# The first two pairs of a three-layer interaction kernel: rotations, loads and 32-row products arranged anew

## The diff under test

The constants and waits below belong together. Layer 0 of period 0 has 4 rotations per pair instead of 5, and a 32-row visit in period 0 adds the rest for both pairs. The first pair's four rotations, made by TensorE, are copied by ScalarE from PSUM to x0rot (keep_turn), so their loads are dropped. The second pair's first four rotations are no longer made by TensorE but loaded, ahead of the first pair's others, and ScalarE copies that pair's x0 to PSUM. The host lays x0 out with its rows twice, and the copy in DRAM is gone. The sum of w0 and its transpose moves from VectorE to GpSimd, and w0j arrives in place.

```diff
-A0 = 5
+A0 = 4
...
-TURNS = [4, 5]
-TURN_BUF = [[0, 1, 2, 0], [1, 2, 0, 1, 0]]
-
-PICK = [(0, 1), (2, 3), (4,)]
+TURN_BUF = [0, 1, 2, 0]
+TURNS = len(TURN_BUF)
+
+PICK = [(0, 1), (2, 3)]
...
+            landed = n * (times - 1 if slot == 0 and max(rots) < TURNS else times)
+            if w.u is not None or landed:
+                yield g, landed if w.u is None else w.u * (n * 2 * PER_TRIP // NX) + landed
...
-        twice = nc.dram_tensor("x0_twice", (2 * M, N), f32).ap()
...
-                window = twice[Q * a0 + q:Q * a0 + q + M, bass.ds(p * PAIRW, PAIRW)]
+                window = xt[Q * a0 + q:Q * a0 + q + M, bass.ds(p * PAIRW, PAIRW)]
...
+            def load_early(a):
+
+                for q in range(Q):
+                    sp.dma_start(x0rot[M * q:M * q + M, 1, a, :],
+                                 xt[Q * a + q:Q * a + q + M, bass.ds(PAIRW, PAIRW)]
+                                 ).then_inc(x_landed[1][a // 2] if a % 2 else early_landed[a // 2], 16)
+
+            def load_w1(rots):
+                sp.dma_start(w_sb[1][:, rots], w1[:, rots]).then_inc(w12_landed[1], 16)
 
             load_rep(sp, 0, 0, range(2))
-            make_twice(0)
             load_rep(sp, 1, 1, range(2))
-            wait_twice(0)
-            for g in (2, 0):
-                load_group(sp, 0, 0, g, range(2))
-            make_twice(1)
-            sp.dma_start(w_sb[1][:], w1).then_inc(w12_landed[1], 16)
-            for g in (1, 3, 4):
-                load_group(sp, 0, 0, g, range(2))
-            wait_twice(1)
-            for g in range(len(LOADS)):
-                load_group(sp, 1, 1, g, range(2) if g < 3 else range(Q))
-            make_twice(2)
+            load_early(0)
+            load_joint(0)
+            for a in (1, 2):
+                load_early(a)
+            load_w1(slice(0, 4))
+            load_early(3)
+            for g in (2, 3):
+                load_group(sp, 0, 0, g)
+            load_w1(slice(4, A))
+            load_group(sp, 0, 0, 4)
+            for g in (2, 3, 4):
+                load_group(sp, 1, 1, g)
             sp.dma_start(w_sb[2][:], w2).then_inc(w12_landed[2], 16)
-            make_twice(3)
-            sp.wait_ge(wj_zeroed, 1)
-            for j in range(4):
-                for blk in range(2):
-                    at = 32 * j + 16 * blk
-                    sp.dma_start(wj_sb[at:at + 16, :, K * blk:K * blk + K], w0j).then_inc(wj_landed, 16)
+            sp.wait_ge(zj_ready, 1)
             load_joint(1)
             sp.wait_ge(xk0_ready[0], 1)
             load_rep(sp, 2, 0)
...
-            nc.gpsimd.tensor_tensor(zv[:, 2, 0, :], x0rot[:, 0, A0 - 1, :], x0rep[:, 0, :], ALU.mult).then_inc(unit4_made, 1)
+            pool.wait_ge(spread_made, 5)
+            pool.wait_ge(wj_landed, 16)
+            nc.gpsimd.tensor_tensor(wj_sb[:, 0, :], wj_sb[:, 0, :], wj_sb[:, 1, :], ALU.add).then_inc(wj_summed, 1)
+            pool.wait_ge(wj_summed, 1)
+            pool.wait_ge(xj_landed, 64)
+            nc.gpsimd.tensor_tensor(zj[0:64], xj[0:64, 0, :], xj[0:64, 1, :], ALU.mult).then_inc(zj_ready, 1)
+            pool.wait_ge(zj_ready, 1)
...
+                        if w.tc == 0 and c < 2:
+                            if k == 3:
+                                pool.wait_ge(turns_kept, 2 * (a0 + na))
+                            else:
+                                pool.wait_ge(early_landed[c], 64)
...
             def first_unit(p, a):
-                z = 3 * p + a // 2
-                dve.wait_ge(rep_landed[p], 16 * Q)
-                dve.wait_ge(turned, sum(TURNS[:p]) + a + 1)
-                x = turn_buf[TURN_BUF[p][a]][:, :]
-                if a % 2 == 0 and z >= NZV:
-                    dve.wait_ge(zv_used, z + 1 - NZV)
-                i = nc.vector.tensor_tensor(zv[:, z % NZV, a % 2, :], x, x0rep[:, p, :], ALU.mult)
-                i.then_inc(half_made if a % 2 == 0 and a < A0 - 1 else zv_ready, 1)
+                z = 2 * p + a // 2
+                out = zv[:, z % NZV, a % 2, :]
+                if p == 0:
+                    dve.wait_ge(rep_landed[0], 16 * Q)
+                    dve.wait_ge(turned, a + 1)
+                    x = turn_buf[TURN_BUF[a]]
+                    nc.vector.tensor_tensor(out[:, 0:BLK], x[:, 0:BLK], x0rep[:, 0, 0:BLK], ALU.mult).then_inc(block0_read, 1)
+                    if a < TURNS - 1:
+                        dve.wait_ge(turns_kept, 2 * a + 1)
+                    i = nc.vector.tensor_tensor(out[:, BLK:PAIRW], x[:, BLK:PAIRW], x0rep[:, 0, BLK:PAIRW], ALU.mult)
+                else:
+                    dve.wait_ge(p1_x0_ready, 1)
+                    dve.wait_ge(x_landed[1][a // 2] if a % 2 else early_landed[a // 2], 64)
+                    if a % 2 == 0 and z >= NZV:
+                        dve.wait_ge(zv_used, z + 1 - NZV)
+                    i = nc.vector.tensor_tensor(out, x0rot[:, 1, a, :], last_two[:, :], ALU.mult)
+                i.then_inc(half_made if a % 2 == 0 else zv_ready, 1)
 
             def first_period():
-                w = When(0)
-                first_unit(0, 0)
-                dve.wait_ge(w0_landed, 64)
-                nc.vector.tensor_tensor(w0_sb[:], w0_sb[:], w0t_sb[:], ALU.add).then_inc(w0_summed, 1)
-                first_unit(0, 1)
-                first_unit(0, 2)
-                first_unit(0, 3)
-                first_unit(1, 0)
-                first_unit(1, 1)
-                sum_over_d(w, 0)
-                for a in range(2, A0):
-                    first_unit(1, a)
+                for p in range(2):
+                    for a in range(A0):
+                        first_unit(p, a)
                 for k in (3, 4, 5):
-                    stage(w, k)
+                    stage(When(0), k)
...
+            def keep_turn(a):
+
+                act.wait_ge(turned, a + 1)
+                if a == TURNS - 1:
+                    unit_made(act, 0, a)
+                for blk in (1, 0):
+                    if blk == 0:
+                        act.wait_ge(block0_read, a + 1)
+                    nc.scalar.copy(x0rot[:, 0, a, BLK * blk:BLK * blk + BLK],
+                                   turn_buf[TURN_BUF[a]][:, BLK * blk:BLK * blk + BLK]).then_inc(turns_kept, 1)
+
             def first_period():
 
-                act.wait_ge(zv_ready, FIRST_CHUNKS0 - 1)
-                act.wait_ge(unit4_made, 1)
-                act.sem_inc(zv_ready, 1)
+                w = When(0)
+                for a in range(TURNS - 1):
+                    keep_turn(a)
+                act.wait_ge(rep_landed[1], 16 * Q)
+                act.wait_ge(turns_kept, 2 * 3)
+                unit_made(act, 0, 2)
+                for blk in range(2):
+                    last = nc.scalar.copy(last_two[:, BLK * blk:BLK * blk + BLK], x0rep[:, 1, BLK * blk:BLK * blk + BLK])
+                last.then_inc(p1_x0_ready, 1)
+                keep_turn(TURNS - 1)
                 act.sem_inc(xk0_ready[0], 1)
-                relu(When(0), 0)
-                act.wait_ge(xk1_ready, 1)
+                act.wait_ge(p1_x0_ready, 1)
+                act.sem_inc(xk0_ready[0], 1)
+                relu(w, 0)
+                act.wait_ge(spread_done, 1)
                 for blk in range(2):
-                    last = nc.scalar.copy(half1[:, 0, BLK * blk:BLK * blk + BLK], last_two[:, BLK * blk:BLK * blk + BLK])
+                    last = nc.scalar.copy(half1[:, 0, BLK * blk:BLK * blk + BLK], xk0[0][:, BLK * blk:BLK * blk + BLK])
                 last.then_inc(half1_ready, 1)
-                act.wait_ge(twice_made[1], 32)
-                for g in range(3):
-                    load_group(act, 1, 1, g, range(2, Q))
-                act.wait_ge(zv_ready, 2 * FIRST_CHUNKS0)
-                act.sem_inc(xk0_ready[0], 1)
-                rest(When(0))
+                unit_made(act, 1, 3)
+                fill_xk1(w, 3)
+                rest(w)
...
+                    outs = {0: (acc[acc_of(w, 0)][:, :], False, True), 1: (acc[acc_of(w, 2)][:, :], True, False)}
...
+            def turn(a):
+
+                pe.wait_ge(rep_landed[0], 16 * Q)
+                buf = TURN_BUF[a]
+                users = [n for n in range(a) if TURN_BUF[n] == buf]
                 if users:
-                    unit_made(pe, *users[-1])
+                    unit_made(pe, 0, users[-1])
+                    pe.wait_ge(turns_kept, 2 * users[-1] + 2)
                 i = next(i for i, rots in enumerate(PICK) if a in rots)
                 for blk in range(2):
                     at = 64 * PICK[i].index(a) + M * blk
                     last = nc.tensor.matmul(turn_buf[buf][:, BLK * blk:BLK * blk + BLK], pick[at:at + M, i, :, :],
-                                            x0rep[at:at + M, p, BLK * blk:BLK * blk + BLK], start=True, stop=True)
+                                            x0rep[at:at + M, 0, BLK * blk:BLK * blk + BLK], start=True, stop=True)
                 last.then_inc(turned, 1)
 
             def unit(p, a):
                 unit_made(pe, p, a)
```

(133 more changed lines are left out.)

15 lines of the change are left out of this document (2 added, 13 removed).

## The program it belongs to

```python
x0 = embeddings                       # (2048, 32, 16): B, M, D
xk = x0
outs = []
for W in (W0, W1, W2):                # (32, 32, 64), (32, 64, 64), (32, 64, 64)
    xk = jax.nn.relu(jnp.einsum('bmd,bhd,mhk->bkd', x0, xk, W))
    outs.append(jnp.sum(xk, axis=2))
return jnp.concatenate(outs, axis=1)  # (2048, 192), float32
```

## Where the time went without the edit

| | before |
|---|---|
| median of 3 runs | 1024.69 us |
| profiled execution | 1025.17 us, span 1023.3 us |
| TensorE (PE) busy | 1016.5 us, 99% |
| VectorE (DVE) busy | 925.2 us, 90% |
| GpSimd (POOL) busy | 890.8 us, 87% |
| ScalarE (ACT) busy | 738.8 us, 72% |
| PE busy in 0 to 5, 5 to 10, 20 to 25, 25 to 30, 35 to 40 us | 3.80, 4.51, 4.91, 4.63, 4.61 us |
| PE busy in 40 to 50 and 100 to 500 us | 9.91 and 399.93 us |
| granted clock of PE, 0 to 1000 us | 1.00 |
| DMA share, 5 to 100 us and 100 to 500 us | 0.95 to 1.05 and 0.70 |

### Its profile

How to read it: one execution, slowest core, us unless ns; L and a number is a source line. 1 busy time by engine, 2 the same in 40 slices (tenths; PEclk the granted TensorE clock), 3 DMA queues, 4 the chain that set the end, 5 groups by cost and what they waited for, 6 DMA issues and landing times.

```text
span 1023.3 us, 16373 instructions
## 1 busy us (share of the span) xinstructions
PE 1016.5 (99%) x4740; PEld 338.9 (33%) x4740; DVE 925.2 (90%) x520; ACT 738.8 (72%) x1244; POOL 890.8 (87%) x229
## 2 busy tenths in 40 slices
PE   9999999999999999999999999999999999999998
PEld 3333333333333333333333333333333333333332
DVE  5898998999989999899988989899898998999986
ACT  1767867777777767777687686786777767777772
POOL 5998979799797997978979799897989979799695
PEclk9999999999999999999999999999999999999999
DMA  9999396594947939389484985929769196792500
GB/s 252 260 249 252 90 235 141 138 212 113 234 115 168 224 94 233 91 194 220 98 189 110 216 199 121 235 51 225 177 149 241 43 225 151 172 212 67 122 0 9
DMA packets 70688, 166.94 MB, mean 163 GB/s; under 512 B 29280, under 2 KB 29536, under 8 KB 70624
## 3 DMA queue, kind: packets, MB, share of 16 engines
q1 hardware_dynamic: 68800, 162.13, 68.2%
q10 hardware_dynamic: 1824, 4.20, 1.5%
HBM read 164.69 MB, written 9.96 MB: 171 GB/s over the span
## 4 chain that ended last, share of the span: by engine, by line
PE 96%; DMA 2%; SPq 1%; POOL 0%; issue 0%; DVE 0%; ACT 0%; POOLq 0%
PE acc L764 69%; PE last_two L764 27%; DMA x0rot<-x_twice 2%; PE acc L796 1%; POOL zp L412 0%; DMA x_twice<-xt 0%; SPq L253 0%; SPq L275 0%; SPq L288 0%; SPq L246 0%; DVE sums L457 0%; ACT act_sb L592 0%; DVE rows L463 0%; PE xk L796 0%; PE last_two L796 0%
## 5 line engine op out<-in xcount | busy, mean ns | idle before, releaser
L412 POOL TENSOR_TENSOR zp<-x0rot,half 128x2048 f32<-128x2048 f32 x192 | 871.5, 4575 | 116.7 <-ACT half L607 106.8
L493 DVE TENSOR_TENSOR zv<-x0rot,xk 128x2048 f32<-128x2048 f32 x316 | 709.6, 2279 | 75.9 <-ACT xk L607 50.4
L764 PE MATMUL acc<-zv,w_sb 128*64 128x512 f32 x2160 | 565.6, 592 | 0.8 <-POOL zp L412 0.4
L764 PE MATMUL acc<-zp,w_sb 128*64 128x512 f32 x1152 | 354.0, 593 | 0.0
L607 ACT COPY half<-act_sb 32x512 f32<-32x512 f32 x504 | 310.6, 616 | 9.5 <-issue 2.4
L764 PEld LDWEIGHTS acc<-zv,w_sb 128*64 128x64 f32 x2160 | 180.1, 137 | 364.6 <-issue 343.9
L607 ACT COPY xk<-act_sb 32x512 f32<-32x512 f32 x504 | 292.6, 581 | 6.4
L764 PE MATMUL last_two<-zv,w_sb 128*64 128x512 f32 x880 | 227.5, 593 | 0.2
L493 DVE TENSOR_TENSOR zv<-x0rot,last_two 128x2048 f32<-128x2048 f32 x64 | 145.8, 2279 | 0.0
L764 PEld LDWEIGHTS acc<-zp,w_sb 128*64 128x64 f32 x1152 | 107.3, 137 | 110.6 <-issue 105.3
L592 ACT ACTIVATE act_sb<-acc 128x512 f32<-128x512 f32 x58 | 34.7, 598 | 133.7 <-PE acc L764 105.4
(11 more groups left out here) (39 smaller groups left out, 105.4 us busy)
## 6 DMA issues: line engine op xcount, KB each, us to landing
x0rot<-x_twice SPq DMA_DIRECT2D x374, 256.0 KB, 8.0
x0rot<-x_twice SPq DMA_DIRECT2D x250, 128.0 KB, 8.4
x0rep<-xt SPq DMA_DIRECT2D x124, 128.0 KB, 2.7
x_twice<-xt SPq DMA_DIRECT2D x64, 128.0 KB, 10.5
xj<-xt SPq DMA_DIRECT2D x60, 64.0 KB, 3.5
x0rot<-x_twice ACTq DMA_DIRECT2D x10, 256.0 KB, 11.3
out<-rows SPq DMA_DIRECT2D x124, 12.0 KB, 7.2
w_sb<-w SPq DMA_DIRECT2D x2, 512.0 KB, 16.5
```

The lines of the kernel that those rows point to most:

```text
L412: i = nc.gpsimd.tensor_tensor(zp[:, z % NZP].rearrange("p a c -> p (a c)").rearrange("p (a c) -> p a c", a=na), x0rot[:, slot, a0:a0 + na, ...
L493: i = nc.vector.tensor_tensor(zv[:, z % NZV].rearrange("p a c -> p (a c)").rearrange("p (a c) -> p a c", a=na), x0rot[:, slot, a:a + na, c ...
L764: last = [nc.tensor.matmul(out[K * blk:K * blk + K, :], lhsT, rhs[blk], start=first, stop=end) for blk in range(2)]
```

## On the chip

About level: a run takes 0.19% more time than it did.

The changed kernel takes 1026.39 us, the median of 11 runs (1024.96 to 1028.08); the kernel before, run beside it, 1024.48 (11 runs). The ratio is 1.0019, with a 95% interval of 1.0011 to 1.0027: slower by 1.9 us, where 1020.8 had been forecast. The profiled execution of the changed kernel took 1027.59 us (span 1025.8), that of the kernel before 1025.17 (span 1023.3); both lie above their kernels' medians, so rows say where time goes, and medians how much.

What follows compares the result with a forecast made beforehand. TensorE was taken to bound from about 40 us on, GpSimd's chain before. GpSimd starting at 17.5 us ends at 31.2 instead of 35.6, 4.4 us gained, with 0.5 us allowed for load waits: 1020.8 us, range 1018.7 to 1022.8.

Steps and rivals of the forecast that it cites:

- The end moves only by what the first period gains or loses: Whole run: TensorE bounds from about 40 us on, idle 0.8 us before its largest matmul group, so only earlier changes count.
- The removed matmuls: TensorE, first period: five rotations and two units, about 0.93 us each, go; said to matter less than GpSimd's start.
- The sum followed GpSimd alone: First period: VectorE's products, last unit, visit, ReLU, spread and copies set GpSimd's start; its three products give 4.4 us.
- the chain of the first period does not run through TensorE: First large stage: its shared last chunk starts at 35.74 us after waiting 0.39 us for GpSimd.
- a third product that ends at 31.2 us: GpSimd, first large stage: three products of 4.55 us without gaps from 17.5 us end at 31.2 instead of 35.6.
- A gain of 4.4 us: First period: GpSimd's three products end at 31.2 us instead of 35.6, counted as time gained.
- The start of GpSimd, 17.5 us: Before the first large stage: visit ends at 14.4 us; ReLU, spread matmuls and two copies take about 3.1 more.
- VectorE's four products: Start of the first period: split in halves, they start near 7.3 us, take about 1.3 us each, end at 12.5.
- The wait for loads, 0.5 us: First period: 0.5 us of waiting allowed because one queue now issues all loads.
- fewer bytes ahead of the first pair's late rotations: Loads of the first period: fewer bytes stand ahead of these rotations, and none pass through the doubled DRAM copy.
- The rival with the lower clock: First large stage: waiting TensorE's clock halves for some 8 us, giving about 1028.5 us; slower was given 0.07.

## Review

### Why the prediction was wrong

**Main cause of the outcome.** The changed kernel is 1.9 us slower because TensorE may not start the first large stage until the second half of w1 has landed. That half is now issued at 16.29 us, behind the loads of two pairs on one queue, and in the profiled execution it landed at 25.2 us, with TensorE idle for the last 2.89. In the kernel before, w1 was issued whole at 9.66 us, landed 12.0 us later, and the stage started at 24.02 us without a wait for it. With that one wait put off to the first chunk that reads the half, and no load moved, the kernel took 1024.17 us, 1.0004 times the kernel before (0.9995 to 1.0014), where the changed kernel took 1.0019 times (1.0011 to 1.0027). The wait costs in two ways, and how the 1.9 us divide between them is not settled: the stage starts late, and in the profiled execution the granted clock fell to 0.50 in the wait, which made the stage 3.04 us longer than at full clock.

**"The end moves only by what the first period gains or loses": right.** In nine profiled executions the rest of the span after the second large stage begins was 983.8 to 984.1 us. The removed matmuls themselves did not count, as said.

**The sum followed GpSimd alone: the step that failed.** The prediction said that the chain of the first period does not run through TensorE, and carried GpSimd's gain, a third product that ends at 31.2 us and not at 35.6, whole to the end. It never asked when the weights land, nor when TensorE could be done. GpSimd's third product did end earlier, near 34.4 us, but the shared chunk that reads it started at 38.54, because TensorE had begun at 25.20, after its wait for w1. Even at full clock, where such a stage takes 13.73 us, that puts the next one at 38.9, and no earlier product could have helped.

The forecast would have failed without that wait too. In the kernel before TensorE had waited only 0.39 us for this product. A gain of 4.4 us means that the second large stage begins at 34.8 us and not at 39.19, and for that TensorE, with 13.73 us of work, would have had to start near 21.1. With the wait put off it started at 23.76. With the clock held as well and half of the later loads on a second queue it started at 23.52, when VectorE's first product of the stage was ready, lost 0.12 us at most to waits in that stage, and began the next at 37.37.

**The start of GpSimd, 17.5 us: too early by 1.1.** VectorE's four products, split in halves, started at 6.36 us and not at 7.3, and ended at 11.3, not 12.5. TensorE then stood idle for 1.49 us ahead of the 32-row visit, because the visit's rows xj landed only at 12.9 us and GpSimd takes 1.25 us for their product; the visit ended at 15.5 us, not 14.4, and GpSimd began at 18.64. The sum had neither the landing of these rows nor their product.

**The wait for loads, 0.5 us: measured 2.22.** The prediction expected fewer bytes ahead of the first pair's late rotations, but one queue for all of them, and made little of the latter. It mattered to the product: with both other losses taken away (the wait put off, TensorE kept busy) the kernel still took 1.0001 times the kernel before (0.9991 to 1.0010), and GpSimd's third product started at 30.5 us for want of a load, against 31.0 in the kernel before. The loads then ran at 234 GB/s from 20 to 30 us; the kernel before, on two queues, ran at 292. Half of the later loads put on a second queue raised 234 to 290 GB/s and brought the product to 29.2 us. Reading x0 itself was not the reason: the kernel before with the host's layout alone read it at 316 GB/s on two queues. Nor was competition, as far as one profiled execution shows: with the second pair's later loads held back the product came no earlier (31.0 us, ratio 0.9996).

The Trainium skill, "DMA: Bandwidth & Descriptors", section "Issuing engines are not separate DMA queues", says that starting transfers on several engines saves only the time to issue them, since all run on the same 16 DMA engines. This case's traces differ: at a DMA share of 1.04 to 1.05 two queues moved 290 GB/s and one 234 from 20 to 30 us, with the same loads in all, though not in the same order. The measurement decides here, for loads of 128 and 256 KB.

**The gain of 4.4 us was read off one execution.** The profiled execution of the kernel before took 1025.17 us and its medians were 1023.83 to 1024.48, so about 0.7 to 1.3 us of what the rows seemed to offer was not there to be gained in the median. An estimate from the spans says the same: the 984 us from the second large stage on, taken off the spans at these medians (about 1022.0 to 1022.6), put that stage near 38.0 to 38.6 us and not at 39.19, and a stage that starts at 24.02 and takes 13.73 us ends at 37.75. Unless TensorE starts earlier, less than 1 us was to be had.

**The rival with the lower clock: its mechanism was in the trace; what it cost in the median is open.** The prediction named TensorE's clock as the strongest way to the other side. In the profiled execution of the changed kernel TensorE stood still from 22.3 to 25.2 us, and the granted clock was then 0.50 (1.2 GHz) up to about 31.2 us; the stage took 16.8 us instead of 13.7. The prediction expected some 8 us of it, brought about by a wait for ScalarE's copies, the ReLU and the spread; the idle stretch ahead of it here was the wait for w1. In this one execution it is the larger part: with the second pair's later loads held back the stage started still later, at 25.64, but at full clock, and the next one at 39.37 and not at 41.97. But with matmuls on zeros in all idle stretches and the wait for w1 kept, the kernel still took 1026.27 us, 1.0027 times the kernel before, and the runs of it with a mean clock of 1.000 took 1025.65 to 1026.28: the loss does not need the lower clock, though no trace shows where those four runs waited. A first attempt, with fewer such matmuls, let the clock fall earlier and settled nothing (1025.48 us).

**What stays open.** With the wait gone, the clock held and two queues, the profiled execution began the second large stage 1.3 us earlier than with one queue, and yet the median was 1024.02 us, 0.9998 times the kernel before (0.9988 to 1.0007). Why these 1.3 us do not reach the median is not settled; the execution with two queues was also the fastest of its ten.

### What to carry to other kernels

Before summing a chain of products, list for each consumer every transfer that it waits for, weights too, with its place in its queue: a reordering that brings data forward pushes something else back. Before a product that comes earlier is counted as time, look how long its consumer waited for it (0.39 us here) and add the consumer's own work to its start: 13.73 us from 24 left little of the 4.4 us that the sum promised. A wait belongs at the first use of what it guards, since here that alone was worth the whole loss. And a forecast read off one profiled execution should first be set beside the median of the runs.

### What was not expected of the hardware

- The DMA engines were as busy with one issuing queue as with two (share 1.04 and 1.05), and moved 234 against 290 GB/s. In the kernel before, with both queues, it was 292, and with the host's layout alone 316.
- The landing of one and the same load varies: the second half of w1, 256 KB, landed 8.9 to 11.4 us after its issue in six profiled executions with the same loads issued ahead of it.
- Where the granted clock falls differs from one kernel to the next with the same head: from about 24.4 us, in an idle stretch of 2.9 us, in the changed kernel, but already in the window from 15 to 20 us, at 0.52, 0.61 and 0.66, in three runs with edits to later work, after idle stretches of 0.8 to 1.8 us. The changed kernel itself had stretches of 1.49 and 0.81 us there and kept 1.00 in that window.
